# A decoder layer's experts regrouped: two passes of 512 tokens in 48 turns, and the row chains' pieces further apart

## The diff under test

The pieces of a chain stand at steps further apart, with one table for all sequences but the last. The experts go in two passes: all eight groups for tokens 0 to 511, then all eight for the rest, so each group's weights are loaded and split twice. All 48 turns are laid out one to a step from step 54 on, without a loop; at each, TensorE does the hidden products of the turn two later and then the output products of its own. The first routing goes from step 46 to 51, the second from 59 to 70, and the last chain's pieces lie beside the turns. The high parts of the weights are all made on ScalarE (after the first two groups it was VectorE), one third of a group a turn, and the low parts on GpSimd. The output of the first half is evacuated, transposed, added and stored during the second pass.

```diff
-AT = {"transpose": 1, "low": 2, "project": 2, "residual": 3, "deviation1": 3, "LN2": 4, "scales": 5,
-      "round": 6, "turn": 8, "context": 9, "residual2": 9, "stats3": 10, "deviation2": 10, "LN3": 12,
-      "transpose3": 12, "low3": 13, "logits": 13, "softmax": 14, "top": 15, "weights": 16}
-
-AT_BEFORE_LAST = {"transpose": 1, "low": 2, "project": 2, "residual": 3, "deviation1": 3, "LN2": 4,
-                  "scales": 5, "round": 6, "turn": 8, "context": 9, "residual2": 9, "stats3": 10,
-                  "deviation2": 10, "LN3": 12, "transpose3": 12, "low3": 14, "logits": 14, "softmax": 15,
-                  "top": 16, "weights": 17}
-AT_LAST = {"transpose": 1, "low": 2, "project": 1, "residual": 3, "deviation1": 3, "LN2": 3,
-           "scales": 5, "round": 7, "turn": 8, "context": 9, "residual2": 10, "stats3": 10, "deviation2": 11,
-           "LN3": 12, "transpose3": 12, "low3": 13, "logits": 13, "softmax": 13, "top": 14, "weights": 14}
-TAIL = 49
-
-
-
-GATE_AT = {0: 48, 1: 48, 2: 50, 3: 52, 4: 55, 5: 56, 6: 60, 7: 61}
-UP_AT = {0: 48, 1: 50, 2: 51, 3: 53, 4: 56, 5: 59, 6: 60, 7: 61}
-OUTPUT_AT = {0: 52, 1: 52, 2: 55, 3: 58, 4: 59, 5: 62}
-GATING_AT = {0: 49, 1: 51, 2: 53, 3: 54, 4: 58, 5: 60}
-ROUTE_AT = (46, 59)
-
-SPLIT_HI_AT = {42: 0, 43: 1}
-SPLIT_LO_AT = {43: ((0, 0), (0, 1)), 44: ((0, 2),), 47: ((1, 0),), 49: ((1, 1),), 50: ((1, 2),)}
-STEPS = 63
+AT = {"transpose": 2, "low": 3, "project": 4, "residual": 5, "LN2": 6, "scales": 7, "round": 9, "turn": 12,
+      "context0": 13, "context1": 14, "LN3": 16, "transpose3": 17, "low3": 18}
+AT_LAST = {"transpose": 2, "low": 3, "project": 7, "residual": 8, "LN2": 9, "scales": 10, "round": 12, "turn": 15,
+           "context0": 16, "context1": 17, "LN3": 19, "transpose3": 20, "low3": 21}
+LOGITS = (23, 19, 20, 22)
+
+
+SPLIT_HI_AT = {43: 0, 45: 1}
+SPLIT_LO_AT = {44: ((0, 0), (0, 1)), 45: ((0, 2),), 47: ((1, 0),), 48: ((1, 1),), 49: ((1, 2),)}
+ROUTE_AT = (51, 70)
+FIRST_HIDDEN = 48
+FIRST_TURN = 54
+HALF_TURNS = GROUPS * CH
+TURNS = 2 * HALF_TURNS
+ROUNDS = 2 * GROUPS
+STEPS = FIRST_TURN + TURNS
...
-    wb = sb("wb", [P, 2, CH, T], F32)
-    tg = sb("tg", [P, 2, T], F32)
-    hf = sb("hf", [P, 2, T], F32)
-    hh = sb("hh", [P, 2, T], F32R)
-    hl = sb("hl", [P, 2, T], F32R)
-    sg = sb("sg", [P, 2, T], F32, over=address["R"])
+    wb = sb("wb", [P, 2, CH, HALF], F32)
+    hf = sb("hf", [P, 2, HALF], F32)
+    hh = sb("hh", [P, 3, HALF], F32R)
+    hl = sb("hl", [P, 3, HALF], F32R)
+    sg = sb("sg", [P, 2, HALF], F32, over=address["R"])
+    tg = sb("tg", [P, 2, HALF], F32, over=address["R"] + 2 * HALF * 4)
...
+        def load_routing(sp, r):
+
+            n, buf, h = r % GROUPS, r % 2, r // GROUPS
             for c in range(CH):
                 lo = c * P
                 while lo < (c + 1) * P:
                     e = lo // NI
                     hi = min((e + 1) * NI, (c + 1) * P)
-                    sp.dma_start(wb[lo - c * P:hi - c * P, buf, c, ts],
-                                 routing_dram[bass.ds(n * GE + e, 1), ts].partition_broadcast(hi - lo)
-                                 ).then_inc(d_wb[buf], 16)
+                    sp.dma_start(wb[lo - c * P:hi - c * P, buf, c, :],
+                                 routing_dram[n * GE + e:n * GE + e + 1, h * HALF:(h + 1) * HALF]
+                                 .partition_broadcast(hi - lo)).then_inc(d_wb[buf], 16)
...
+        def split_lo(pool, r, part):
+
+            pool.wait_ge(g["ghi"], 3 * r + part + 1)
+            pool.tensor_tensor(gl[:, r % 2, part], wstage[:, r % 2, part], gh[:, r % 2, part].bitcast(F32),
+                               ALU.subtract).then_inc(g["glo"], 1)
+
+        def split_of(q):
+
+            r, part = (q + 1) // CH + 1, (q + 1) % CH
+            return (r, part) if 2 <= r < ROUNDS else None
 
         def turn_tmul(pool, q):
 
-            grp, c, hs, j = turn(q)
-            if c == 0:
-                pool.wait_ge(d_wb[grp], 16 * WB_DMAS * (q // (TURNS // 2) + 1))
+            r, c = divmod(q, CH)
+            pool.wait_ge(d_wb[r % 2], 16 * WB_DMAS * (r // 2 + 1))
             pool.wait_ge(g["silu"], q + 1)
-            pool.tensor_tensor(tg[:, j, hs], sg[:, j, hs], wb[:, grp, c, hs], ALU.mult).then_inc(g["tmul"], 1)
+            pool.tensor_tensor(tg[:, q % 2], sg[:, q % 2], wb[:, r % 2, c], ALU.mult).then_inc(g["tmul"], 1)
...
+            act.activation(hh[:, q % 3], hf[:, q % 2], ACT.Copy).then_inc(g["hhi"], 1)
+
+        def split_hi(act, r, part):
+
+            act.wait_ge(d_wst[r % 2], 16 * WST_DMAS * (r // 2 + 1))
+            if r == 0 and part == 0:
+                act.wait_ge(g["t_ready"], NB * NPAIR)
+            if r >= 2:
+                done = CH * (r - 1)
+                act.wait_ge(g[("gate", "up", "down")[part]], done)
+            act.activation(gh[:, r % 2, part], wstage[:, r % 2, part], ACT.Copy).then_inc(g["ghi"], 1)
+
+        def evacuate_output(eng, k, h):
+
+            eng.wait_ge(g["down"], HALF_TURNS * (h + 1))
+            dst, src = yt[:, k, h * HALF:(h + 1) * HALF], ps[:, 4 + 2 * h + k, :]
+            if k == 0:
+                eng.activation(dst, src, ACT.Copy).then_inc(g["yev"], 1)
+            else:
+                eng.tensor_copy(dst, src).then_inc(g["yev1"], 1)
...
+        def turn_hidden(pe, q, part):
+
+            r, c = divmod(q, CH)
+            h, buf = r // GROUPS, r % 2
+            hs = slice(h * HALF, (h + 1) * HALF)
+            if q == 0 and part == 0:
+                pe.wait_ge(g["s_max"], 2 * NB * NPAIR)
+                pe.wait_ge(g["e_ready"], NB * NPAIR)
+            if q % HALF_TURNS == 0 and part == 0:
+                pe.wait_ge(g["yh"], NB // 2 * (h + 1))
+                pe.wait_ge(g["yl"], NB // 2 * (h + 1))
+            if c == 0:
+                weights_ready(pe, r, part)
+            if q >= 2:
+                pe.wait_ge(g["silu" if part == 0 else "hmul"], q - 1)
             cs = [slice(k * GW + c * P, k * GW + (c + 1) * P) for k in range(KT)]
-            f32_product(pe, ps[:, bank, :], [gh[:, buf, part, s] for s in cs], [gl[:, buf, part, s] for s in cs],
-                        [zth[:, k, hs] for k in range(KT)], [ztl[:, k, hs] for k in range(KT)], True, True
+            f32_product(pe, ps[:, 2 * part + q % 2, :], [gh[:, buf, part, w] for w in cs],
+                        [gl[:, buf, part, w] for w in cs], [zth[:, k, hs] for k in range(KT)],
+                        [ztl[:, k, hs] for k in range(KT)], True, True
...
+                                 [hh[:, q % 3]], [hl[:, q % 3]], q % HALF_TURNS == 0, True)
+            mm.then_inc(g["down"], 1)
...
-        def split_hi(dve, n, buf, part, i):
-
-            dve.wait_ge(d_wst[buf], (i + 1) * (16 * WST_DMAS))
-            dve.tensor_copy(gh[:, buf, part], wstage[:, buf, part]).then_inc(g["ghi"], 1)
...
+            store_routing(0)
+            for r in range(2):
+                load_routing(sp, r)
+            for r in range(2, ROUNDS):
+                sp.wait_ge(g["ghi"], 3 * (r - 1))
+                sp.wait_ge(g["glo"], 3 * (r - 1))
+                load_group(sp, r % GROUPS, r % 2)
+                if r == GROUPS:
+                    store_routing(1)
+                sp.wait_ge(g["tmul"], CH * (r - 1))
+                load_routing(sp, r)
+                if r == ROUNDS - 2:
+                    for b in range(NB // 2):
+                        store_rows(b)
+            for b in range(NB // 2, NB):
+                store_rows(b)
...
+                q = step - FIRST_TURN
+                if q >= 0:
+                    turn_tmul(pool, q)
+                for ln, name in ((1, "residual"), (2, "context1")):
+                    b = rows_of(step - (ln == 2), name)
+                    if b is not None:
+                        rsqrt(pool, ln, b)
...
+                for r, part in SPLIT_LO_AT.get(step, ()):
+                    split_lo(pool, r, part)
+                if q >= 0 and split_of(q):
+                    split_lo(pool, *split_of(q))
...
+                if step in SPLIT_HI_AT:
+                    for part in range(3):
+                        split_hi(act, SPLIT_HI_AT[step], part)
+                if q >= 0:
+                    if split_of(q):
+                        split_hi(act, *split_of(q))
+                    turn_hhi(act, q)
+                    if q == HALF_TURNS:
+                        evacuate_output(act, 0, 0)
+            evacuate_output(act, 0, 1)
...
+                for t in range(2):
+                    b = rows_of(step, f"context{t}")
+                    if b is not None:
...
+            def rows_out(h):
+
+                pe.wait_ge(g["yev"], h + 1)
+                pe.wait_ge(g["yev1"], h + 1)
+                if h:
+                    pe.wait_ge(g["fin"], NB // 2)
+                for b in range(NB // 2 * h, NB // 2 * (h + 1)):
+                    for t in range(2):
+                        for k in range(KT):
```

(249 more changed lines are left out.)

262 lines of the change are left out of this document (43 added, 219 removed).

## The computation

```python
x = x + mhsa(layernorm(x))            # 16 heads of 16, causal, with its own LayerNorm
x = x + einsum('emk,enk->emn', fp8_128(layernorm(x)), fp8_128x128(ctx))   # one 256x256 matrix a sequence
z = layernorm(x)
probs = softmax(z @ router_w.T)                       # 32 experts
rw, sel = top_k(probs, 8); rw = rw / rw.sum()
for e in range(32):                                   # w_e: rw where e was chosen, else 0
    x = x + ((silu(z @ wg[e]) * (z @ wu[e])) @ wd[e]) * w_e[:, None]   # 256x96, 256x96, 96x256
```

## Where the time went without the edit

| what | value |
|---|---|
| median of 3 | 435.89 us (435.6 to 438.23) |
| profiled execution | 435.72 us, span 433.8 us |
| busy: PE, PEld, DVE | 355.9 (82%), 277.9 (64%), 218.2 us (50%) |
| busy: ACT, POOL | 175.7 (41%), 230.2 us (53%) |
| mean granted TensorE clock | 0.905 |
| DMA | 27.56 MB |
| chain that ended last, by engine | PE 63%, DVE 14%, ACT 10%, POOL 4%, DMA 4% |

### One profiled run, no edit

One profiled execution on the slowest core, in us unless ns is written; L12 is line 12 of the kernel. 1 busy time (PEld: TensorE's weight loads), 2 busy tenths in 40 slices (PEclk: granted clock), 3 DMA queues, 4 the chain that ended last, 5 costly groups with the idle time before them and its releaser, 6 DMA issues.

```text
span 433.8 us, 5813 instructions
## 1 busy us (share of the span) xinstructions
PE 355.9 (82%) x2039; PEld 277.9 (64%) x2041; DVE 218.2 (50%) x476; ACT 175.7 (41%) x286; POOL 230.2 (53%) x201
## 2 busy tenths in 40 slices
PE   0388866899867866673898889899999999999996
PEld 0267544566635654461675668688888888888884
DVE  4777686756277445447346333235334234234235
ACT  2236323488366456671443423123232232232231
POOL 2453269777558557755573022565654654654430
PEclk9999989899697656855799699999999999999999
DMA  7300000071000000000660045190909073410002
GB/s 241 119 1 2 0 0 2 5 178 46 0 5 2 0 5 0 2 0 1 186 184 2 6 146 137 28 237 23 232 2 238 16 168 86 102 43 2 0 0 97
DMA packets 30072, 27.56 MB, mean 64 GB/s; under 512 B 18424, under 2 KB 26016, under 8 KB 30048
## 3 DMA queue, kind: packets, MB, share of 16 engines
q1 hardware_dynamic: 29552, 26.48, 23.3%
q10 hardware_dynamic: 496, 0.76, 0.6%
HBM read 25.93 MB, written 1.18 MB: 62 GB/s over the span
## 4 chain that ended last, share of the span: by engine, by line
PE 63%; DVE 14%; ACT 10%; POOL 4%; DMA 4%; issue 3%; SPq 2%; DVEq 0%; ACTq 0%; POOLq 0%
PE ps L491 45%; PE ps L1111 3%; PE ps L1090 3%; ACT pt L916 2%; DMA wraw<-in_L_attn_Wo 2%; PE ps L1114 2%; PE ps L1094 2%; PE ps L1039 2%; DVE mx L1468 2%; PE ps L1040 2%; POOL tg L361 1%; PE ps L1135 1%; PE ps L1243 1%; DVE pl L1354 1%; ACT pth L922 1%
## 5 line engine op out<-in xcount | busy, mean ns | idle before, releaser
L491 PE MATMUL ps<-zth,gh 128*128 128x512 f32 x192 | 76.1, 396 | 0.7 <-issue 0.7
L491 PE MATMUL ps<-zth,gl 128*128 128x512 f32 x192 | 75.5, 393 | 0.0
L491 PE MATMUL ps<-ztl,gh 128*128 128x512 f32 x192 | 75.5, 393 | 0.0
L345 POOL TENSOR_TENSOR gl<-wstage,gh 128x768 fp32r<-128x768 f32 x24 | 44.0, 1837 | 49.6 <-DVE gh L654 49.6
L686 DVE TENSOR_TENSOR hf<-ps,tg 128x512 f32<-128x512 f32 x36 | 24.9, 692 | 84.7 <-POOL tg L380 84.7
L833 POOL TENSOR_TENSOR ptl<-pt,pth 128x768 f16<-128x768 f32 x32 | 52.6, 1645 | 14.9 <-ACT pth L922 14.7
L380 POOL TENSOR_TENSOR tg<-sg,wb 128x512 f32<-128x512 f32 x36 | 46.4, 1292 | 23.3 <-ACT sg L477 23.3
L477 ACT ACTIVATE sg<-ps 128x512 f32<-128x512 f32 x36 | 21.5, 597 | 65.4 <-PE ps L491 65.4
L491 PEld LDWEIGHTS ps<-zth,gh 128*128 128x128 f32 x192 | 36.8, 191 | 8.7 <-issue 1.1
L491 PEld LDWEIGHTS ps<-zth,gl 128*128 128x128 f32 x192 | 36.5, 190 | 7.8
L491 PEld LDWEIGHTS ps<-ztl,gh 128*128 128x128 f32 x192 | 36.6, 191 | 7.4
(11 more groups left out here) (162 smaller groups left out, 722.1 us busy)
## 6 DMA issues: line engine op xcount, KB each, us to landing
wb<-routing_t SPq DMA_DIRECT2D x12, 384.0 KB, 4.7
wstage<-in_L_ffn_w_gate SPq DMA_DIRECT2D x16, 192.0 KB, 4.7
wstage<-in_L_ffn_w_up SPq DMA_DIRECT2D x16, 192.0 KB, 5.0
wstage<-in_L_ffn_w_down SPq DMA_DIRECT2D x8, 384.0 KB, 5.6
wb<-routing_t SPq DMA_DIRECT2D x12, 256.0 KB, 4.9
wb<-routing_t SPq DMA_DIRECT2D x20, 128.0 KB, 4.1
wb<-routing_t SPq DMA_DIRECT2D x8, 192.0 KB, 3.0
xs<-in_x SPq DMA_DIRECT2D x4, 256.0 KB, 7.7
```

What stands on the lines that cost most here:

```text
L345: pool.tensor_tensor(gl[:, buf, part], wstage[:, buf, part], gh[:, buf, part].bitcast(F32), ALU.subtract).then_inc(g["glo"], 1)
L491: mm = pe.matmul(dst, a, b, start=first and k == 0 and j == 0, stop=last and k == n - 1 and j == 2, skip_group_check=True)
```

## Measured

Run time went down by 5.6%.

The changed kernel takes 410.04 us (median of 4, 408.42 to 411.12) against 435.75 us (median of 4): a ratio of 0.944 (95% interval 0.936 to 0.952), 25.7 us less. The ratios are taken from fast runs alone, so they can differ a little from the quotient of the medians.

A forecast was written before the change was run, and what follows sets the result against it. It took TensorE's in-order list to bound the kernel, with waits in attention and idle time behind it. Savings of 9 + 6 us less costs of 2 and 1 us gave 12 us, so 424 us, range 412 to 435.

The forecast's parts named there:

- 9 us for attention: In attention, up to about 200 us: more steps between chain pieces take away 9 us of 16.2 us TensorE waits for transposes.
- 6 of the 12 idle us from 200 to 279 us: Where the first twelve turns stand among the last chains: 6 us of TensorE's 12 us idle time would go.
- the later routing would leave a gap: First output product waits for the first routing, five steps later, behind attention; hidden products and chain pieces fill only part.
- 1 us on chain pieces that share GpSimd with the turns: Stalls where chain pieces share GpSimd with turns: a cost of 1 us.
- A turn stayed bound by TensorE: In the 48 turns: TensorE's 18 products take 4.09 us a turn; GpSimd and ScalarE both stay under that.
- where 3.13 was put: GpSimd's work per turn: a product and a split, 1.29 + 1.84 = 3.13 us.
- where 2.3 was: ScalarE's work per turn: a SiLU, a copy of the product and a weight copy, 2.3 us in all.
- The fear that splits and loads would hold the turns at 4.5 us: Doubled GpSimd splits or loads make turns 4.5 us, not 4.09: 20 us more, ending at 444 us; slower given 0.12.
- The output transposes put into the stream: First half's output transposes move into the stream: about 2 us cost there, little saved at the end.

## Looking back

### Why the prediction came out too high

**The cause.** TensorE works through one list in order. In the kernel before, pieces of the row chains stood in it before they were ready, so TensorE stopped in attention and ran the work behind each stop at a lower clock. Setting the pieces further apart shortened attention, from the first to the last product with the values, by 24.6 us, from 102.6 to 78.0 us, of 27.2 us in the profiled spans. With the close steps of the first three sequences put back alone, the changed kernel took 434.47 us, as much as the kernel before (435.61 us). That is shown. That the new turns let the saving through is shown in part: with their start moved behind the third chain's logits the kernel took 414.62 instead of 410.04 us.

**The step that failed: 9 us for attention.** The forecast of 424 us was the old time less 9 us in attention and 6 us behind it, plus 2 us and 1 us of new costs. For attention it took the 16.2 us that TensorE waits for the chains' transposes, supposed a bit more than half of it would go, and wrote 9 us. TensorE's idle time from 80 us to attention's end fell from 24.2 to 14.0 us, by 10.2 us. That this is near 9 is partly luck: the waits that were counted went almost whole, from 16.2 to 0.2 us, and other waits grew by some 6 us, those for ScalarE's exponentials from 1.4 to 4.6 us and those for VectorE's sums over the heads from 0.6 to 3.5 us.

What the sum left out is the work between the waits. The page showed it before: PEclk fell to 5 and 6 in the second half of attention. TensorE was busy 15.8 us less in that stretch. About 1.1 us of this lies ahead of the first product with the values (9.09 us busy from 80 us to there before, 8.03 us after): the changed kernel was only further on at 80 us. About 4.2 us is moved, not saved (the second sequence's transposes and logits, 0.88 + 3.33 us by their starts, which stood inside the stretch and now stand behind). The rest, some 10.5 us, goes with the granted clock, 0.78 before and 0.90 after, between its levels of 1.2 and 2.4 GHz. That the clock is a cause and not only a mark was shown by filling five of these waits with products of constants in the old kernel: clock 0.91, attention 6.8 us shorter, the kernel at 429.05 instead of 435.61 us, every wait still in the list. That the clock accounts for the other 3.7 us too follows by subtraction only, not from a run of its own.

The Trainium skill, on its page "TensorE: Matmul & The Clock Gate", section "HAM oscillation — how this bites in real kernels", describes this for waits on DMA: such waits throttle the clock again, and the work behind them starts cold. The trace agrees for waits on other engines: the old kernel ran from 140 to 170 us, with a wait of 4.75 us in it, at a mean clock of 0.61, and the products with the values, 0.18 us each just before that wait, took 0.22 us behind it.

```profile
140.00:170.00 30.00, 22.64 (x190) 18.21 (x190) 14.82 (x45) 16.16 (x27) 18.65 (x19) 0.61 0.01 2
```

```profile
149.86 0.18 PE L1135 MATMUL ps<-vs,ptl 128*128 128x51 bf16 x1
...
155.68 1.08 PE L1231 MATMUL ps<-cst,zs 128*128 128x128 f32 x4 [4.75 <-ACT zs L440]
156.56 0.25 PE L1135 MATMUL ps<-vs,pth 128*128 128x51 bf16 x1
156.63 0.22 PE L1135 MATMUL ps<-vs,ptl 128*128 128x51 bf16 x1
```

**The second step: 6 of the 12 idle us from 200 to 279 us.** Little of it came. From the last product with the values to the last output product it was 234.3 us before and 233.8 us after, although the 4.2 us of moved work now stand there. TensorE's idle time ahead of the first output product grew from 11.4 to 13.4 us and fell behind it from 7.4 to 3.9 us, so 1.5 us less in all. The same step warned that the later routing would leave a gap. There is a gap, but the routing does not make it: TensorE waited 4.8 us for the first routing before and, at the products that follow it in the list, 0.8 us after. What stands there are two waits on the third normalisation (8.4 us) and one on the attention rows (3.6 us).

```profile
PE ps L1075 <- DVE wrt L643: 4.8, 1, 4.8
```

```profile
PE ps L1037 <- ACT wT_sb L732: 0.8, 1, 0.8
```

In the chain that ended last (start, us, what), two weight splits on GpSimd stand right ahead of the attention rows' scaling that the 3.6 us wait is for. The forecast put 1 us on chain pieces that share GpSimd with the turns; this one place already cost more.

```profile
171.93 3.92 POOL gl L343 x2
175.85 0.73 POOL zs L331 x2
```

**What the turns are for.** Shorter attention leaves the chains' ends standing behind it. With the old turns and the first two chains spaced, attention was 15.0 us shorter, but 11.4 us of it came back before the first output product, and the kernel took 431.63 us. Some 7.1 us of the 11.4 are work (TensorE busy 26.0 us there instead of 18.9, with 106 products instead of 91) and 4.1 us are idle time. In the changed kernel the first output product comes ahead of the third sequence's logits; starting the turns four steps later, behind them, costs 6.1 us in that stretch, but leaves the kernel over 20 us faster than before. So where the turns start explains only a part. Where the first two turns' hidden products stand does not matter: five steps later the kernel took 408.58 us.

The comparison with the old turns is not a clean one, since their steps leave no room for the full spacing. Of the 23.5 us between the profiled spans of that kernel and the changed one, 9.6 lie in attention itself (87.6 and 78.0 us), 7.2 in the stretch behind it, 3.8 from the first to the last output product and the rest at the ends. Whether the 9.6 us come from the third chain's spacing or from the new order inside a step is not shown: a try with a third chain spaced made a new 13.7 us wait on GpSimd and took 440.38 us. How much the old turns could keep with a better table stays open.

**What held.** A turn stayed bound by TensorE: 0.227 us a product before and after (654 products in 148.54 us, 348 in 78.92 us). GpSimd has 1.46 + 1.85 = 3.31 us a turn where 3.13 was put, ScalarE about 2.1 us where 2.3 was; loads of 9.5 MB more cost nothing that shows. The fear that splits and loads would hold the turns at 4.5 us did not come true. The output transposes put into the stream cost 0.87 us, not 2, and the end is 0.7 us shorter.

### What to carry to other kernels

In an in-order list, price a stall at its wait plus what the work behind it takes longer at the lower clock: here TensorE's idle time fell by 10.2 us and its busy time, for the same products, by about 10.5 us more, of which 6.8 us came back by raising the clock alone. Read the granted clock of the stretch before pricing a removed wait, and where waits cannot be removed, try filling them. Spacing also moves a chain's end into the next phase, so look for independent work to put ahead of the pieces that are not ready: here the turns begun ahead of the third chain's logits and not behind them were worth 4.6 us by the medians.

### What was not expected of the hardware

VectorE's low-part subtraction (the product less its high part) took 0.68 to 0.69 us each time in the old loop, and up to 2.11 us (mean 1.11) in the changed kernel, where GpSimd's weight split falls into the same time. The view of that line, the kernel before and then the changed one:

```profile
L691 DVE TENSOR_TENSOR hl<-hf,hh x36: 681/686/694, 288.0 to 424.3; 128x512 fp32r<-128x512 f32 x36
```

```profile
L543 DVE TENSOR_TENSOR hl<-hf,hh x48: 691/867/2106, 200.0 to 398.6; 128x512 fp32r<-128x512 f32 x48
```

The timeline of the changed kernel around 334 us (start, us), VectorE and then GpSimd:

```profile
334.02 1.91 DVE L543 TENSOR_TENSOR hl<-hf,hh 128x512 fp32r<-128x512 f32 x1 [1.36 <-ACT hh L418]
```

```profile
333.54 1.84 POOL L343 TENSOR_TENSOR gl<-wstage,gh 128x768 fp32r<-128x768 f32 x1 [1.68 <-ACT gh L428]
335.34 1.74 POOL L356 TENSOR_TENSOR tg<-sg,wb 128x512 f32<-128x512 f32 x1
```

The subtraction ends at 335.93 us, 0.55 us after the split's end at 335.38, as if it had only then begun (the subtractions at 301.22 and 318.36 us, which also began beside a split, end 0.55 us behind it too), and the next GpSimd product takes 1.74 us instead of 1.29. The Trainium skill, page "SBUF — State Buffer", section "Who interferes with whom", says that a VectorE instruction with two SBUF inputs contends with a GpSimd instruction that reads SBUF; these rows agree. It cost little here, since the turns were bound by TensorE: its idle time ahead of the output products that wait for a low part was 3.9 us in all, and 3.3 us before.
